# Last FFN layer of a two-layer perceiver: the first gate product is issued ahead of the row sums, and GpSimd's scale expansions are issued one unit ahead until the third product

## The chip, the cores and the metric

The kernel runs on 8 cores of one Trainium2 chip, the same program on each. Core c works on batch entry c // 2 and, in the last layer, on one half of the 64 rows of that entry. No core waits for another. The metric is the device time in microseconds of the slowest core.

## What is computed

The reference runs two layers on x (4 batches x 64 rows x 1024): cross attention, self attention and an FFN in each, every one behind a layer norm and with a residual sum. Everything ahead of the last FFN is outside the change. The last FFN has weights in 4 bits with a scale and a zero point per group of 128 rows:

```
def _dequant(qweight, scales, qzeros, g_idx):
    w = (qw[:, None, :] >> shifts[None, :, None] & MAXQ).reshape(-1, qweight.shape[1])
    z = ((qz[:, :, None] >> shifts[None, None, :] & MAXQ) + 1).reshape(qzeros.shape[0], -1)
    return (w.astype(scales.dtype) - z[g_idx].astype(scales.dtype)) * scales[g_idx]
Wg, Wu, Wd = (_dequant(...) for gate, up, down)      # 1024x2752, 1024x2752, 2752x1024
h = jax.nn.silu(xf @ Wg) * (xf @ Wu)
x = x + h @ Wd
```

## The kernel before

**The stream ahead of it.** SyncE streams 98 chunks of float32 weights (1 MB each, some smaller loads beside them) through a ring of 9 slots. TensorE multiplies them as they land. The last 16 chunks are the dense projection of the second self attention (`dense`, helper line 185). Then no weight is loaded any more: the 9 ring slots become 18 half slots (NW = 18), in which the FFN's dequantised weights are made.

**The units of the last FFN.** Gate and up are cut into 48 units (NP), the down projection into 24 more (NI = 72). A gate or up unit is (j, m, q): j is one of the 8 positions in a packed word, m is gate (0) or up (1), q = 0, 1 or 2 the part of the columns. A unit's weights are made in three steps. TensorE expands the group scales of the unit over 128 rows with a one-hot matrix (`expand(i)`, line 990 for gate and up, 996 for down; 2 matmuls of 512 columns, or 4 of 176 for q = 2), into a pair of PSUM banks. Then the codes are multiplied with the expanded scales into a ring half slot (128x1024 float32, or 128x704 for q = 2). VectorE does that straight from PSUM for two units in three (line 1627). Every third unit, from 12 on, is GpSimd's (line 663): ScalarE first copies its codes (`keep_codes`, line 1297) and its expanded scales (`keep_scale`, line 1302) to SBUF, as GpSimd multiplies from there. So E18, E21, E24, E27 ... below are expansions for GpSimd, the others for VectorE.

**Who waits for what.** The semaphores around the change are:
- `expand(i)` of a VectorE unit waits until the VectorE unit two before it is made (`weight_vec`; these units take two pairs of banks in turn); of a GpSimd unit until ScalarE has copied the scales of the GpSimd unit before it (`scale_kept`, one pair of banks).
- Unit i (i at or above 18) is written only when the unit 18 below it has been used by a product: VectorE and GpSimd wait for `gu_used` to reach i - 17.
- VectorE also runs the extractions of the down weights' 4-bit codes (`unpack_down`, line 1611, 128x1024 int32 in SBUF), ahead of units 20, 24, 28, 32, 36 and 40.
- Product t takes units t - 1 and t for q = 1, and unit t alone for q = 2 (line 1078; 4 products, each a float32 matmul in two passes, so x8 in the trace, of 512 or 176 columns). I call them P1, P2, P4, P5, P7, ... by t. P1 adds 2 to `gu_used`, P2 adds 1, P4 adds 2 and so on.

**The order on TensorE around the change.** It is written out by hand: keep-warm matmuls and the layer norm's swap (line 1003, 207); the turn of the rows (32 small matmuls, line 1021) into banks 4 and 5; E16 and E17; a wait for the two copies of the turned rows (`xj_act` by ScalarE, line 1313, `xj_dve` by VectorE, line 1645); the row sums per group (32 small matmuls, line 1033), which VectorE scales by -1 (line 1649, `xs_ready`); then, in a loop over t, `expand_below(limit)` and the product. `expand_below` issues expansions up to a limit that moves with t, and those of GpSimd's units up to POOL_AHEAD = 3 units further. P2 also waits for `xs_ready`, which the zero point products (line 1057) need.

The order that comes out is, up to P7 (before, then after the change):

```
before  turn E16 E17 [copies] sums E18 E21 E19 P1 E20 [xs] P2 E24 E22 P4 P5 E23 E27 P7
after   turn E16 [copies] P1 E17 E18 sums E19 E20 E21 [xs] P2 E24 E22 P4 P5 E23 E27 P7
```

Of the kernel before, what the change touches and what calls it, by code (L numbers as in the profile page):

```python
# [49 lines left out]
INTER, PACK = 2752, 8  # L50
# [8 lines left out]
SOWN = S // 2  # L59
# [49 lines left out]
def build(nc, a, y_d):  # L109
    with ExitStack() as ctx:  # L110
# [6 lines left out]
        V, A, M, G = nc.vector, nc.scalar, nc.tensor, nc.gpsimd  # L117
# [4 lines left out]
        xT = sb("xT", [P, KT, S], F32)  # L122
# [36 lines left out]
        def bank(i, n=1):  # L159
            return ps[:, i:i + n, :].rearrange("p b c -> p (b c)")  # L160
# [244 lines left out]
        def key_block(q):  # L405
# [57 lines left out]
        xj_done, xj_act, xj_dve, xs_done, xs_ready, spread_vec, spread_pool, code_kept, scale_kept, weight_vec, weight_pool, unpacked, gu_used = sems(  # L463
            "xj_done xj_act xj_dve xs_done xs_ready spread_vec spread_pool code_kept scale_kept weight_vec weight_pool unpacked gu_used")
# [6 lines left out]
        UNIT_ITEMS = [(e + 2 * b, m, q) for m in range(2) for e in range(2) for b in range(4) for q in range(3)]  # L471
        DOWN_ITEMS = [(e + 2 * b, rb) for e in range(2) for rb in range(3) for b in range(4)]
        NP, NI = len(UNIT_ITEMS), len(UNIT_ITEMS) + ND


        NW = 2 * NF
        xs_block, down_block, hs_block = bank(5)[:, 256:256 + SOWN], bank(3)[:, 256:512], bank(2)[0:32, 0:SOWN]
        LEAD, EARLY = 3, 4
# [6 lines left out]
        def w_pair(i):  # L485
            return w_slot(i).rearrange("p (h n) -> p h n", h=2)

        def w_four(i):
            w = PIECES[1][1]
            return w_slot(i)[:, 0:4 * w].rearrange("p (b i n) -> p b i n", b=2, i=2)  # L490

        POOL_FIRST = 12
        POOL_UNITS = [i for i in range(POOL_FIRST, NI - 3) if i % 3 == 0]
        POOL_NO = {i: n for n, i in enumerate(POOL_UNITS)}
# [16 lines left out]
        def made(eng, i):  # L511

            if i in POOL_NO:
                eng.wait_ge(weight_pool, POOL_NO[i] + 1)
            else:
                eng.wait_ge(weight_vec, VEC_NO[i] + 1)
# [29 lines left out]
        def gu_bank(m, q):  # L546
            return bank(((4, 5), (2, 3))[m][q])

        def tile(c):
            return slice(SOWN * c, SOWN * (c + 1))  # L550
# [115 lines left out]
        def _(_m):  # L666

            for k in range(KT):
                M.wait_ge(split_lo_done, SPLIT_AT[FIRST["kvx"] + k // 2, k % 2])
                for n in range(4):  # L670
                    ins = kv_steps(n, (k,))
# [24 lines left out]
            for b in range(4):  # L696
                ins = M.transpose(bank(0)[:, b * P:(b + 1) * P], qrow0[:, b * P:(b + 1) * P], ident[:])
            ins.then_inc(qk_turned, 1)
            M.wait_ge(rot_done, 2)
            for j in range(KV0):  # L700
                ins = M.transpose(bank(1 if j < 4 else 4)[:, j % 4 * S:(j % 4 + 1) * S], krow0[0:S, j * P:(j + 1) * P],
                                  ident[0:S, 0:S])
# [6 lines left out]
            for b in range(4):  # L709
                for h in range(2):  # L710
                    ins = M.matmul(bank(2, 2)[half(h), b * 256:(b + 1) * 256], qT0[:, b * P + h * S:b * P + (h + 1) * S],
                                   kblk[:, 4 * h + b].rearrange("p h c -> p (h c)"), start=True, stop=True,
                                   skip_group_check=True)
# [4 lines left out]
            for i in range(8):  # L718
                ins = M.transpose(bank(i // 4)[:, i % 4 * P:(i % 4 + 1) * P],
                                  prob0[:, 2 * i:2 * i + 2, :].rearrange("p h c -> p (h c)"), ident[:])  # L720
# [5 lines left out]
            for h in range(2):  # L726
                for i in range(8):
                    j, o = 4 * h + i // 2, i % 2
                    ins = M.matmul(bank(2 + h)[half(o), j % 4 * S:(j % 4 + 1) * S], vblk[:, j, :], pT0[:, i, h * S:(h + 1) * S],
                                   start=True, stop=True, skip_group_check=True)  # L730
# [15 lines left out]
            for k in range(KT):  # L746
                for h in range(2):
                    ins = M.matmul(bank(1)[half(h), 0:8], xT_of(k), gate0[:, k, :], start=(k == 0), stop=(k == KT - 1),
                                   skip_group_check=True)
# [6 lines left out]
            for w in range(2):  # L756
                for h in range(2):
                    ins = M.matmul(bank(1 + w)[half(h), :], routeT[0:8, 0:S], scales0[0:8, w, h * HALF:(h + 1) * HALF],
                                   start=True, stop=True, skip_group_check=True)
# [56 lines left out]
            for k in range(KT):  # L816
                for pi, (a_, w) in enumerate(PAIRS):
                    for h in range(2):
                        ins = M.matmul(bank(4)[half(h), :], (xTh, xTl)[a_][:, k, :],  # L819
                                       wkv[w][:, k, (1 - h) * HALF:(2 - h) * HALF], start=(k == 0 and pi == 0),  # L820
                                       stop=(k == KT - 1 and pi == 2), skip_group_check=True)
# [5 lines left out]
            for h in range(KVX):  # L827
                ins = M.transpose(bank(5)[:, h * S:(h + 1) * S], krow3[64:128, h * P:(h + 1) * P], ident[64:128, 64:128])
# [143 lines left out]
            def expand(i):  # L972

                if i in POOL_NO:
                    if POOL_NO[i] >= 1:
                        M.wait_ge(scale_kept, POOL_NO[i])
                    if i == GATE_FREE:
                        M.wait_ge(sil_done, 2)
                elif VEC_NO[i] >= 2:
                    M.wait_ge(weight_vec, VEC_NO[i] - 1)  # L980
                b = expand_bank(i)
                if i < NP:
                    j, m, q = UNIT_ITEMS[i]
                    table = slice((m * PACK + j) * P, (m * PACK + j + 1) * P)
                    for part in range(2 if q == 2 else 1):
                        w = PIECES[q // 2][1]
                        c0 = (PIECES[1][0] if q == 2 else 0) + part * w
                        for h in range(2):
                            r = slice(64 * (q % 2) + 32 * h, 64 * (q % 2) + 32 * h + 3 * GROUPS[0])
                            ins = M.matmul(bank(b + h)[:, part * w:(part + 1) * w], hot[r, table], s3[r, m, c0:c0 + w],  # L990
                                           start=True, stop=True, skip_group_check=True)
                else:
                    t, rows, _, _ = down_tile(i - NP)
                    for h in range(2):
                        r = slice(64 * h, 64 * h + 3 * GROUPS[1])
                        ins = M.matmul(bank(b + h)[0:rows, :], hotd[r, t * P:t * P + rows], s3d[r, :], start=True, stop=True,  # L996
                                       skip_group_check=True)
                ins.then_inc(spread_pool if i in POOL_NO else spread_vec, 1)

            def keep_warm(out, n):  # L1000

                for _ in range(n):
                    M.matmul(out, identh[:], hot[:, 0:out.shape[1]], start=True, stop=True, skip_group_check=True)
# [8 lines left out]
                    expand(i)  # L1012


            keep_warm(bank(5)[:, 256:512], 7)
            ln_swap(5)
            keep_warm(bank(WD_BANK)[:, 0:256], 13)
            M.wait_ge(ln_rows, 6)
            for j in range(PACK):
# [3 lines left out]
                                   own[half(h), tile(h)], start=True, stop=True, skip_group_check=True)  # L1023
                if j % 4 == 3:
                    ins.then_inc(xj_done, 1)
            for i in range(NW - 2, NW):
                expand(i)
            M.wait_ge(xj_act, 1)
            M.wait_ge(xj_dve, 1)
            M.wait_ge(rows_set, 1)  # L1030
            for m in range(2):
                for j in range(PACK):
                    ins = M.matmul(xs_block[group_rows(m)], hotT[:, m * PACK + j, 0:8], xT[:, j, 0:SOWN],
                                   start=(j == 0), stop=(j == PACK - 1), skip_group_check=True)
            ins.then_inc(xs_done, 1)
            POOL_AHEAD = 3
            vec_next, pool_next = [NW], [next(i for i in POOL_UNITS if i >= NW)]

            def expand_below(limit):

                while vec_next[0] < min(limit, NI) or pool_next[0] < min(limit + POOL_AHEAD, NI - 3):
                    if vec_next[0] in POOL_NO:
                        vec_next[0] += 1
                    elif pool_next[0] < min(limit, vec_next[0]) + POOL_AHEAD and pool_next[0] < NI - 3:
                        expand(pool_next[0])
                        pool_next[0] += 3
                    else:
                        expand(vec_next[0])
                        vec_next[0] += 1

            def zero_products(m, q):

                q0, w = PIECES[q]
# [6 lines left out]

            for t in range(NP):

                expand_below(min(NP + EARLY, max(NW + 2 + 3 * t // 4, t + LEAD)))
                j, m, q = UNIT_ITEMS[t]
                if q == 0:
                    continue
                if q == 1:
                    made(M, t - 1)
                made(M, t)
                if t == 2:  # L1070
                    M.wait_ge(xs_ready, 2)
                if t == NP // 2 + 1:
                    M.wait_ge(scale_kept, pools_below(GATE_FREE))
                if t % 24 in (13, 17):
                    zero_products(m, q - 1)
                for c in range(4):
                    w = w_four(t)[:, c % 2, c // 2] if q == 2 else w_pair(t - 1 + c // 2)[:, c % 2]
                    ins = M.matmul(gu_bank(m, q - 1)[tile(c), 0:w.shape[1]], xT[:, j, 0:SOWN], w, start=(j == 0),  # L1078
                                   stop=(j == PACK - 1), skip_group_check=True)
                ins.then_inc(gu_used, 3 - q)  # L1080
            expand_below(NP + EARLY)
            for n in range(6):
                jl, (r0, rows) = n // 3, RB[n % 3]
# [11 lines left out]
            for u in range(ND):  # L1095
                t, rows, n, c = down_tile(u)
# [697 lines left out]
```

## Time and profile before

| | us |
|---|---|
| time before, median of 2 runs | 477.8 (477.42 to 478.18) |
| time of the profiled execution | 478.17 |
| its span on the slowest core (core 4) | 476.4 |
| spans of the 8 cores | 469.7 to 476.4 |

The profile is of one execution. The time counted for that execution is 1.77 us more than its span, for what lies around the first and the last instruction. The slowest core decides the time; cores 0, 4 and 6 lie within 0.8 us of each other, the others 2.6 us or more below the slowest. The span starts at 0 on each core; all times of rows below are microseconds from there. PE is TensorE, DVE is VectorE, ACT is ScalarE, POOL is GpSimd.

### The profile page before, as it was taken

The numbers are of one execution on the slowest core, as the hardware profiler recorded it, in microseconds if no ns is written. First come the engines' busy times: TensorE is split into PE (matmuls) and PEld (weight loads), VectorE is DVE, ScalarE is ACT, GpSimd is POOL, SyncE is SP. The second block draws the span as 40 slices with busy tenths as digits, with TensorE's granted clock in tenths as the row PEclk, the third lists the DMA queues.
The fourth block names the chain that finished last, engine by engine and source line by source line (L and its number), as shares of the span: only waits on it lengthen the run. The fifth ranks groups of instructions, "written<-read, shape, count | busy, mean of one in ns | idle before, by whom it ended". The sixth has DMA issues, their size and how long they took to land.

```text
span 476.4 us, 7575 instructions; the slowest of 8 cores (469.7 to 476.4 us)
## 1 busy us (share of the span) xinstructions
PE 427.1 (90%) x3181; PEld 207.0 (43%) x3203; DVE 257.2 (54%) x416; ACT 166.8 (35%) x295; POOL 81.9 (17%) x75
## 2 busy tenths in 40 slices
PE   0897999999999998999999996999997777899997
PEld 0562844835644433655555562333342213322331
DVE  2579235676731112855555535113678575598666
ACT  3475122223111124544444431025330103576460
POOL 0000000000015657700000000000000001487371
PEclk9998999999999999999999997999999999799999
DMA  8999999629279999997444558999999997000000
GB/s 226 323 334 264 337 342 340 209 74 295 75 206 292 307 292 334 339 338 258 177 178 177 177 190 274 274 316 341 338 343 343 349 337 221 1 1 3 1 1 12
DMA packets 17669, 110.05 MB, mean 231 GB/s; under 512 B 3363, under 2 KB 3795, under 8 KB 5195
## 3 DMA queue, kind: packets, MB, share of 16 engines
q1 hardware_dynamic: 17107, 105.60, 67.5%
q0 software_dynamic: 528, 3.97, 2.8%
q8 instruction: 25, 0.41, 0.4%
q14 instruction: 9, 0.07, 0.0%
HBM read 109.42 MB, written 0.13 MB: 230 GB/s over the span
## 4 chain that ended last, share of the span: by engine, by line
PE 58%; DMA 25%; DVE 10%; ACT 3%; issue 2%; SPq 2%; DVEq 0%; ACTq 0%
DMA ring<-in_stream 25%; PE ps L185 22%; PE ps L875 6%; PE ps L315 4%; PE ps L312 4%; PE ps L1078 4%; PE ps L865 3%; PE ps L799 3%; DVE ring L1627 2%; PE ps L1105 2%; DVE ring L1446 1%; PE ps L990 1%; PE ps L996 1%; PE ps L819 1%; DVE region_a L299 1%
## 5 line engine op out<-in xcount | busy, mean ns | idle before, releaser
L185 PE MATMUL ps<-ring,xT 128*64 128x512 f32 (+1 forms) x480 | 108.7, 600 | 4.2 <-ACT xT L242 3.5
L185 PEld LDWEIGHTS ps<-ring,xT 128*64 128x64 f32 x480 | 33.7, 141 | 63.8 <-issue 56.1
L663 POOL TENSOR_TENSOR ring<-xT_split,region_c 128x1024 f32<-128x1024 bf16 x10 | 21.7, 2174 | 213.0 <-ACT region_c L1302 205.8
L312 PE MATMUL ps<-region_a 128*128 128x256 bf16 x384 | 45.9, 277 | 13.1 <-DVE region_a L299 13.1
L312 PEld LDWEIGHTS ps<-region_a 128*128 128x128 bf16 x384 | 37.5, 100 | 22.2 <-DVE region_a L299 13.6
L1627 DVE TENSOR_TENSOR ring<-region_a,ps 128x1024 f32<-128x1024 uint8 (+1 forms) x36 | 37.1, 1067 | 17.5 <-PE ps L990 14.0
L315 PE MATMUL ps<-region_a 128*128 128x512 bf16 x184 | 43.8, 383 | 0.7 <-issue 0.5
L185 PE MATMUL ps<-ring,region_b 128*64 128x512 f32 x128 | 30.8, 604 | 11.4 <-DMA ring<-in_stream 11.4
L1241 ACT CAST region_a<-ps 128x512 bf16<-128x512 f32 (+1 forms) x48 | 21.4, 482 | 45.4 <-PE ps L865 45.4
L299 DVE TENSOR_TENSOR region_a<-ring,region_a 128x1024 bf16<-128x1024 f32 x16 | 19.0, 1222 | 22.6 <-ACT region_a L291 22.5
L185 PE MATMUL ps<-ring,region_a 128*64 128x512 f32 x128 | 30.8, 604 | 0.0
L875 PEld LDWEIGHTS ps<-region_b,region_a 128*128 128x128 bf16 (+1 forms) x432 | 24.1, 97 | 14.8 <-issue 9.7
L1543 DVE TENSOR_TENSOR region_a<-ps,region_a 128x512 bf16<-128x512 f32 (+1 forms) x48 | 23.6, 548 | 11.7 <-ACT region_a L1241 11.7
L875 PE MATMUL ps<-region_b,region_a 128*128 128x128 bf16 (+1 forms) x432 | 28.6, 219 | 0.8 <-DVE region_a L1543 0.8
L315 PEld LDWEIGHTS ps<-region_a 128*128 128x128 bf16 x192 | 18.6, 100 | 20.8 <-issue 2.1
L336 ACT CAST region_b<-ps 128x512 bf16<-128x512 f32 x16 | 9.1, 588 | 48.7 <-PE ps L312 25.8
L1078 PE MATMUL ps<-ring,xT 128*32 128x512 f32 (+1 forms) x256 | 25.3, 482 | 0.4 <-ACT region_b L1302 0.4
L630 POOL DMA_DIRECT2D stage<-in_s_gu x6 | 3.7, 611 | 125.8 <-DVE x L1485 124.6
L291 ACT CAST region_a<-ring 128x1024 bf16<-128x1024 f32 x16 | 16.1, 1044 | 22.7 <-DMA ring<-in_stream 22.7
L1627 DVE TENSOR_TENSOR ring<-region_b,ps 128x1024 f32<-128x1024 uint8 (+1 forms) x17 | 20.0, 1216 | 5.0 <-PE ps L996 4.9
L799 PE MATMUL ps<-region_b,region_c 128*128 128x512 bf16 x82 | 20.5, 379 | 0.7
L341 DVE TENSOR_TENSOR region_b<-ps,region_b 128x512 bf16<-128x512 f32 x16 | 10.7, 686 | 19.2 <-ACT region_b L336 19.2
(210 smaller groups left out, 557.6 us busy)
## 6 DMA issues: line engine op xcount, KB each, us to landing
ring<-in_stream SPq DMA_DIRECT2D x96, 1024.0 KB, 17.3
region_a<-in_qw POOLq DMA_DIRECT2D x1, 2752.0 KB, 16.3
ring<-in_stream SPq DMA_DIRECT2D x4, 512.0 KB, 8.5
region_b<-in_qd SPq DMA_DIRECT2D x1, 1024.0 KB
stage<-in_s_gu POOLq DMA_DIRECT2D x6, 144.0 KB, 8.2
region_b<-in_qd SPq DMA_DIRECT2D x1, 352.0 KB
x<-in_x SPq DMA_DIRECT2D x1, 256.0 KB, 10.0
region_c<-in_bias SPq DMA_DIRECT2D x1, 256.0 KB
```

The costliest lines, as they stand in the source:

```text
L185: ins = M.matmul(out[half(h), 0:n], lhs(c * kts + k), w[:, k, h * n:(h + 1) * n], start=(first and k == 0), stop=(last and k == kts - 1), ...
L291: A.copy(split_target(name, i)[0][:, c], slot(g)[:, c]).then_inc(split_hi_done, 1)
L299: V.tensor_tensor(lo[:, c], slot(g)[:, c], hi[:, c], ALU.subtract).then_inc(split_lo_done, 1)
L312: ins = M.matmul(out[:, hh * 256:(hh + 1) * 256], wkv[w][:, k, head * P:(head + 1) * P], ctxT[a_][:, c % 2, k, :], start=(f and hh == 0), ...
L315: ins = M.matmul(out, ctxT[a_][:, c % 2, k, (r - 2) * P:(r - 1) * P], wkv[w][:, k, 512:1024], start=f, stop=l, skip_group_check=True)
L663: G.tensor_tensor(w_slot(i)[0:rows], code_sb[n % 2][0:rows], scale_sb[n % 2][0:rows], ALU.mult).then_inc(weight_pool, 1)
L799: ins = M.matmul(bank(2 * (n % 2) + q), qx[a_][:, 2 * n:2 * n + 2, :].rearrange("p h t -> p (h t)"), kx[w][:, n // 4, q * 512:(q + 1) * 51 ...
L875: ins = M.matmul(pv_block, pTx[a_][0:rows, kt, :], vx[w][0:rows, kt, (n // 4) * P:(n // 4 + 1) * P], start=(kt == 0 and pi == 0), stop=(kt ...
L1078: ins = M.matmul(gu_bank(m, q - 1)[tile(c), 0:w.shape[1]], xT[:, j, 0:SOWN], w, start=(j == 0), stop=(j == PACK - 1), skip_group_check=True)
L1241: A.copy(pTx[0][0:rows, 4 * q:4 * q + k, :], key_block(q).rearrange("p (k c) -> p k c", k=k)).then_inc(px_hi, 1)
L1543: V.tensor_tensor(pTx[1][0:rows, 4 * q:4 * q + k, :], key_block(q).rearrange("p (k c) -> p k c", k=k), pTx[0][0:rows, 4 * q:4 * q + k, :], ...
L1627: V.tensor_tensor(out, code, scale_of(i), ALU.mult).then_inc(weight_vec, 1)
```

## The change

P1 is taken out of the loop and issued right behind the wait for the two copies of the turned rows; E17, E18 and the row sums come behind it. Until the third product index (t up to 2) the expansions of GpSimd's units are issued one unit ahead and not three, so that E21 comes behind E19 and E20. The body of a product becomes the function `gate_up`. Nothing is added or removed: all matmuls, copies and waits are there before and after. From t = 3 on the order is the same. The queues of the other engines keep their order.

```
--- before.py
+++ after.py
@@ -1012,6 +1012,33 @@
                     expand(i)
 
 
+            POOL_AHEAD = 3
+            vec_next, pool_next = [NW], [next(i for i in POOL_UNITS if i >= NW)]
+
+            def expand_below(limit, ahead=POOL_AHEAD):
+
+                while vec_next[0] < min(limit, NI) or pool_next[0] < min(limit + ahead, NI - 3):
+                    if vec_next[0] in POOL_NO:
+                        vec_next[0] += 1
+                    elif pool_next[0] < min(limit, vec_next[0]) + ahead and pool_next[0] < NI - 3:
+                        expand(pool_next[0])
+                        pool_next[0] += 3
+                    else:
+                        expand(vec_next[0])
+                        vec_next[0] += 1
+
+            def gate_up(t):
+
+                j, m, q = UNIT_ITEMS[t]
+                if q == 1:
+                    made(M, t - 1)
+                made(M, t)
+                for c in range(4):
+                    w = w_four(t)[:, c % 2, c // 2] if q == 2 else w_pair(t - 1 + c // 2)[:, c % 2]
+                    ins = M.matmul(gu_bank(m, q - 1)[tile(c), 0:w.shape[1]], xT[:, j, 0:SOWN], w, start=(j == 0),
+                                   stop=(j == PACK - 1), skip_group_check=True)
+                ins.then_inc(gu_used, 3 - q)
+
             keep_warm(bank(5)[:, 256:512], 7)
             ln_swap(5)
             keep_warm(bank(WD_BANK)[:, 0:256], 13)
@@ -1023,31 +1050,18 @@
                                    own[half(h), tile(h)], start=True, stop=True, skip_group_check=True)
                 if j % 4 == 3:
                     ins.then_inc(xj_done, 1)
-            for i in range(NW - 2, NW):
-                expand(i)
+            expand(NW - 2)
             M.wait_ge(xj_act, 1)
             M.wait_ge(xj_dve, 1)
+            gate_up(1)
+            expand(NW - 1)
+            expand_below(NW, 1)
             M.wait_ge(rows_set, 1)
             for m in range(2):
                 for j in range(PACK):
                     ins = M.matmul(xs_block[group_rows(m)], hotT[:, m * PACK + j, 0:8], xT[:, j, 0:SOWN],
                                    start=(j == 0), stop=(j == PACK - 1), skip_group_check=True)
             ins.then_inc(xs_done, 1)
-            POOL_AHEAD = 3
-            vec_next, pool_next = [NW], [next(i for i in POOL_UNITS if i >= NW)]
-
-            def expand_below(limit):
-
-                while vec_next[0] < min(limit, NI) or pool_next[0] < min(limit + POOL_AHEAD, NI - 3):
-                    if vec_next[0] in POOL_NO:
-                        vec_next[0] += 1
-                    elif pool_next[0] < min(limit, vec_next[0]) + POOL_AHEAD and pool_next[0] < NI - 3:
-                        expand(pool_next[0])
-                        pool_next[0] += 3
-                    else:
-                        expand(vec_next[0])
-                        vec_next[0] += 1
-
             def zero_products(m, q):
 
                 q0, w = PIECES[q]
@@ -1060,24 +1074,17 @@
 
             for t in range(NP):
 
-                expand_below(min(NP + EARLY, max(NW + 2 + 3 * t // 4, t + LEAD)))
-                j, m, q = UNIT_ITEMS[t]
-                if q == 0:
+                expand_below(min(NP + EARLY, max(NW + 2 + 3 * t // 4, t + LEAD)), POOL_AHEAD if t > 2 else 1)
+                _, m, q = UNIT_ITEMS[t]
+                if q == 0 or t == 1:
                     continue
-                if q == 1:
-                    made(M, t - 1)
-                made(M, t)
                 if t == 2:
                     M.wait_ge(xs_ready, 2)
                 if t == NP // 2 + 1:
                     M.wait_ge(scale_kept, pools_below(GATE_FREE))
                 if t % 24 in (13, 17):
                     zero_products(m, q - 1)
-                for c in range(4):
-                    w = w_four(t)[:, c % 2, c // 2] if q == 2 else w_pair(t - 1 + c // 2)[:, c % 2]
-                    ins = M.matmul(gu_bank(m, q - 1)[tile(c), 0:w.shape[1]], xT[:, j, 0:SOWN], w, start=(j == 0),
-                                   stop=(j == PACK - 1), skip_group_check=True)
-                ins.then_inc(gu_used, 3 - q)
+                gate_up(t)
             expand_below(NP + EARLY)
             for n in range(6):
                 jl, (r0, rows) = n // 3, RB[n % 3]
```

## Rows read from the trace of the kernel before

**Rows 1.** The page: its head

```profile
span 476.4 us, 7575 instructions; the slowest of 8 cores (469.7 to 476.4 us)
```

**Rows 2.** The chain that ended last, core 4: start us, us, what

```profile
409.65 1.02 ACT region_c L1302
...
416.17 1.11 DVE ring L1627 x2
```

**Rows 3.** Timeline, core 4, TensorE: start, us, work [idle before]

```profile
405.13 2.11 PE L1021 MATMUL ps<-own,ln 64*64 64x32 f32 x32 [0.17 <-DVE ln L222]
...
407.68 1.39 PE L1033 MATMUL ps<-xT,region_c 128*8 128x32 f32 x32
...
410.72 0.61 PE L990 MATMUL ps<-region_c,region_a 24*128 24x512 bf16 x4 [1.11 <-ACT region_c L1302]
...
411.26 1.94 PE L1078 MATMUL ps<-ring,xT 128*32 128x512 f32 x8
...
413.54 0.82 PE L1078 MATMUL ps<-ring,xT 128*32 128x176 f32 x8
...
414.29 0.81 PE L990 MATMUL ps<-region_c,region_a 24*128 24x512 bf16 x4
...
415.02 1.36 PE L1078 MATMUL ps<-ring,xT 128*32 128x512 f32 x16
...
416.86 0.32 PE L990 MATMUL ps<-region_c,region_a 24*128 24x176 bf16 x4 [0.47 <-DVE ring L1627]
...
417.55 0.39 PE L990 MATMUL ps<-region_c,region_a 24*128 24x512 bf16 x2 [0.37 <-ACT region_c L1302]
...
417.87 1.06 PE L1078 MATMUL ps<-ring,xT 128*32 128x512 f32 x8
```

**Rows 4.** Timeline of the same stretch, the other engines

```profile
407.29 0.29 DVE L1645 COPY xT<-ps 128x128 f32<-128x128 f32 x1 [1.42 <-PE ps L1021]
...
408.02 1.03 ACT L1297 CAST xT_split<-region_a 128x1024 bf16<-128x1024 uint8 x1
...
413.31 2.14 POOL L663 TENSOR_TENSOR ring<-xT_split,region_c 128x1024 f32<-128x1024 bf16 x1 [5.80 <-PE ps L1078]
413.32 1.22 DVE L1627 TENSOR_TENSOR ring<-region_a,ps 128x1024 f32<-128x1024 uint8 x1 [3.29 <-PE ps L1078]
...
415.92 2.81 DVE L1627 TENSOR_TENSOR ring<-region_a,ps 128x704 f32<-128x704 uint8 x3
```

**Rows 5.** Windows, core 4: length, busy PE, PEld, DVE, ACT, POOL, clock, DMA

```profile
408.00:409.00 1.00, 1.00 (x27) 0.90 (x23) 1.00 (x2) 1.00 (x2) 0.00 (x0) 0.51 0.00 0
...
414.00:415.00 1.00, 1.00 (x12) 0.21 (x4) 1.00 (x2) 0.00 (x0) 1.00 (x1) 0.58 0.00 0
```

**Rows 6.** Timeline, core 2: turn of the rows, P1, end of the up products

```profile
401.55 2.11 PE L1021 MATMUL ps<-own,ln 64*64 64x32 f32 x32 [0.17 <-DVE ln L222]
...
406.84 1.06 PE L1078 MATMUL ps<-ring,xT 128*32 128x512 f32 x8
...
443.63 0.93 DVE L1655 TENSOR_TENSOR region_b<-region_b,ps 128x512 f32<-128x512 f32 x2 [1.14 <-PE ps L1078]
```

**Rows 7.** Timeline, core 4: GpSimd's products and VectorE's extractions

```profile
416.20 2.15 POOL L663 TENSOR_TENSOR ring<-region_c,region_b 128x1024 f32<-128x1024 bf16 x1 [0.75 <-PE ps L1078]
...
418.65 0.68 DVE L1611 TENSOR_SCALAR region_b<-region_b 128x1024 int32<-128x1024 int32 x1
...
421.30 2.14 POOL L663 TENSOR_TENSOR ring<-region_c,region_b 128x1024 f32<-128x1024 bf16 x1
421.33 2.67 DVE L1611 TENSOR_SCALAR region_b<-region_b 128x1024 int32<-128x1024 int32 x1
```

**Rows 8.** Timeline, core 4, later: a wait of TensorE, and the end of the up products

```profile
430.24 0.32 PE L990 MATMUL ps<-region_c,region_a 24*128 24x176 bf16 x4 [0.58 <-DVE ring L1627]
...
448.91 0.94 DVE L1655 TENSOR_TENSOR region_b<-region_b,ps 128x512 f32<-128x512 f32 x2 [1.14 <-PE ps L1078]
```

**Rows 9.** Windows, core 4: the same columns, one long stretch

```profile
416.20:448.90 32.70, 30.68 (x340) 8.07 (x332) 27.65 (x26) 19.88 (x22) 23.84 (x11) 1.00 0.01 2
```

## The prediction

> **What bounds the kernel now.** I read the page's head first: the slowest core spans 476.4 us [rows 1], and its execution counts 478.17, so 1.77 us lie around the span. The change touches only the start of the last FFN, so I went from the chain of waits to the timeline of that stretch. The reader is to see that the chain passes from engine to engine there: at 409.65 it is ScalarE's copy of E18's scales, at 416.17 VectorE's product [rows 2]. TensorE's own rows say why. Behind the row sums (407.68, 1.39 us) comes E18, and then E21 stands in front of P1. E21 waits for ScalarE to copy E18's scales, 1.11 us of idle time, and P1 starts only at 411.26 although units 0 and 1 have long been made [rows 3]. VectorE and GpSimd may not write units 19 and 18 before P1 has freed units 1 and 0: both start at 413.31 and 413.32, after 3.29 and 5.80 us of idle time [rows 4]. That late start comes back on TensorE: E23 waits 0.47 us for VectorE's unit 20, and E27 0.37 us for the copy of unit 24's scales [rows 3].
>
> In the same stretch TensorE's granted clock is 0.51 in the window from 408, the lower level (1.2 GHz), after the 32 small matmuls of the turn; it is 0.58 in the window from 414, so it rises some 0.35 us before 415 [rows 5]. P1 takes 1.94 us there [rows 3], and 1.06 us on core 2, at the upper level (2.4 GHz) [rows 6].
>
> From 416.2 to 448.9 TensorE is busy 30.68 of 32.70 us, at full clock [rows 9]. So it leaves little to catch up: a product that starts earlier there ends the kernel earlier, as long as VectorE keeps up. The end of that stretch is marked by VectorE's product at line 1655 [rows 8].
>
> **The change, part by part.** No instruction and no DMA is added or removed; the queues of SyncE, GpSimd, ScalarE and VectorE keep their order. What changes is the order of TensorE's first dozen groups. I follow it on core 4, with the clock low between the same two instants.
>
> *P1.* VectorE's copy of the turned rows ends at 407.29 + 0.29 = 407.58 [rows 4]. P1 starts at 407.65 in place of 411.26. The first 0.35 us run at the upper clock, a third of 1.06; the other two thirds are 1.28 of 1.94. End: 409.3.
>
> *E17, E18, row sums.* A pair of expansions at the low clock takes 0.6 to 0.8 us [rows 3]; E17 and E18 were not beside each other before, and I take 1.05 for both. E18 is out at 410.35, and its scales are copied at 411.35, by the copy's 1.02 us [rows 2]. The sums, wholly at the low clock, take a bit more than 1.39: 1.5. They end at 411.85. VectorE scales them in 0.4, so `xs_ready` comes at 412.3.
>
> *E19, E20, E21.* Three expansions by the same rows: 1.0 us, to 412.85. E21's wait for E18's scales (411.35) is over by then, so the 1.11 us are gone. P2 follows at 412.85, where it was at 413.54, and needs 0.75.
>
> *What is late next.* E24 waits for ScalarE's copy of E21's scales, and E21 now comes later than before: 412.85 + 1.02 = 413.9. The copy of unit 21's codes (1.03 us [rows 4]) is done at 412.4, ahead of it. So E24 and E22 run from 413.9 to 414.65, and P4 starts at 414.65 instead of 415.02 [rows 3]. At this point only 0.37 us are left of P1's 3.6: the wait has moved from E21 to E24.
>
> *What comes behind P4.* VectorE makes unit 17 only after E17, at 409.75 in place of about 408.9; nobody needs it before E20. It then makes unit 19 at 412.35 instead of 413.32. GpSimd makes unit 18 at 411.4 instead of 413.31, until 413.55. The extraction behind unit 19 starts at 413.5 and takes 0.68 [rows 7], and unit 20 (0.88) is done at 415.1, where it was at 416.80, the first third of the three products from 415.92 [rows 4]. P4 and P5 take 1.36 and end at 416.0, so E23 no longer waits its 0.47. ScalarE copies the codes of unit 24 at 413.9 and its scales by 415.95, so E27 doesn't wait its 0.37 either. P7 then starts 0.37 + 0.47 + 0.37 = 1.2 us earlier: at 416.65 in place of 417.87.
>
> *VectorE's lead.* Unit 22 needs P4's end, 415.7, and began at 416.8 before: 1.1 us earlier. Unit 23 needs E23: 1.0 us earlier. TensorE's lead is 1.2, VectorE's 1.0, and TensorE still waits for VectorE later, 0.58 us at 430.24 [rows 8]. So the smaller lead reaches the end: **1.0 us**.
>
> *Bounds.* From below: if both waits behind P5 came back, the lead would be P4's 0.37. From above: 1.2 us, and 0.58 more if the wait at 430.24 goes too, 1.8. I take 1.0, as each of its steps has a row near it.
>
> *The port of VectorE and GpSimd.* The extraction takes 0.68 us alone. The one at 421.33, issued 0.03 us behind GpSimd's product at 421.30, takes 2.67: it stood until that product was over (423.44) and ran then [rows 7]. That is 1.99 us of VectorE. In the changed order VectorE reaches the extraction ahead of unit 24's place at about 417.75. GpSimd's product of unit 21 starts at P4's end, 415.7, and ends at 417.85; its next, unit 24, is free to start at once, since P7 ends at 417.7. Before, there were 0.70 us between these two products and the extraction fitted in. I count no gain and no loss here, since the extraction is issued 0.1 us ahead of unit 24's product.
>
> The Trainium skill ("SBUF — State Buffer", section "Who interferes with whom") states that the two engines' shared port pair goes to whoever issues first, for the whole instruction. By that rule the trace agrees at 421.30, and the sum stays where it is as long as VectorE is first; where GpSimd is first it is the slower rival below.
>
> *The sum.* For the profiled execution: 478.17 - 1.0 = 477.17. Its own time is 0.37 above the median of the runs shown, so by the median 477.8 - 1.0 = **476.8 us**, 0.2% less. About 2% is what a measurement of this kernel can tell from no change, so this counts as no change.
>
> **The rivals.**
>
> *The lead is lost on the way (no gain).* What speaks for it: P4 leads by only 0.37, and TensorE's clock need not rise where it did. With P1 drawn forward, the stretch of small matmuls (E17, E18, sums) lies behind it, and the low clock could last beyond 414.65. P4 and P5 (1.36) would then take about 1.94 / 1.06 times as long, 2.5 us, 1.1 more, and eat the lead of 1.2. Against it: TensorE has fewer idle spots than before up to there. Time: 477.7.
>
> *The clock stays up or comes back sooner (more gain).* Core 2 never had the low clock there. From the turn of the rows to line 1655 it took 443.63 - 401.55 = 42.08 us [rows 6], core 4 448.91 - 405.13 = 43.78 [rows 3, 8]: 1.70 us. P1's wide matmuls now stand between two groups of small ones, which speaks for it. Against it: the clock fell before P1's new place could count for much, and three cores are within a microsecond of being the slowest, so all would have to be spared. With half to all of it, 476.8 - 0.85 to 476.8 - 1.7: 475.1 to 476.0, middle 475.5. The wait at 430.24 going (0.58) gives nearly the same.
>
> *The port turns (slower).* GpSimd's product of unit 24 gets the port ahead of the extraction at about 417.75. It decides if that product starts before the extraction is issued, and my margin is 0.1 us. VectorE then stands for 1.99 us more. It had a lead of 1.0, so it is 1.0 us behind the kernel before, and as TensorE already waits for it at 430.24, that comes through: 477.8 + 1.0 = 478.8. It needs that the old collision at 421.33 stays as well; if one only takes the place of the other, VectorE keeps its lead from there on. That is what speaks against it.
>
> **How the numbers follow.** Forecast, 476.3 to 477.3: chance 0.46. Lead lost, 477.4 to 478.0: 0.22. Clock or later wait better, 475.1 to 476.2: 0.20. Port turned, above 478.2: 0.12. The two runs shown differ by 0.76 us, so I add about 0.3 on either side. The range 475.4 to 478.4 holds the forecast, all of the lost lead and most of the better clock, and leaves out the bulk of the port case and the extreme of the better one, together under 0.2. None of the cases reaches 2% (9.6 us): faster 0.01, within 2% 0.98, slower 0.01; the two hundredths are for something that I have not seen.
>
> **What would show it.** In the changed kernel, counted from the start of the turn of the rows (405.13 here): P1 at +2.5 us (before +6.1), GpSimd's unit 18 at +6.3 (before +8.2), VectorE's unit 19 at +7.2 (before +8.2), P4 at +9.5 with a wait of E24 for ScalarE (before +9.9), no wait of E23 and E27, P7 at +11.5 (before +12.7), line 1655 at +42.8 (before +43.8), and from there to the end the same time as before. P4 earlier by much more than 0.4 would say that E24's wait is not what I think. A waiting E23 or E27 would make the carry wrong, and a 2.7 us extraction at about +13 would be the port. A granted clock that falls or rises at other places relative to the turn speaks for one of the clock cases, and then single cores must be compared with cores at the same clock.

## The result, and the profile after

The changed kernel takes 475.52 us against 477.68 us before (medians of 25 and 24 runs), a ratio of 0.9954 (0.9938 to 0.9969). That is 2.2 us less where 1.0 was forecast. It is within 2%, as was forecast. The first profiled execution took 476.9 us; its slowest core, 4, is not a typical one, as the windows show. In some executions the cores of one die (0 to 3, or 4 to 7) are longer at a lower clock; the ratios leave these out, and of the profiled executions below only that of e2 is one.

The timeline of core 0 of the changed kernel, TensorE and two products of the other engines; line 1048 is the turn, 1038 a product, 1062 the sums, 990 expansions, 1634 VectorE's product, 1618 its extraction, 1662 the end of the up products:

```profile
403.25 2.11 PE L1048 MATMUL ps<-own,ln 64*64 64x32 f32 x32 [0.17 <-DVE ln L222]
...
405.80 1.06 PE L1038 MATMUL ps<-ring,xT 128*32 128x512 f32 x8
...
407.26 0.99 PE L1062 MATMUL ps<-xT,region_c 128*8 128x32 f32 x32
...
408.19 0.64 PE L990 MATMUL ps<-region_c,region_a 24*128 24x512 bf16 x8
...
408.56 2.15 POOL L663 TENSOR_TENSOR ring<-xT_split,region_c 128x1024 f32<-128x1024 bf16 x1 [2.93 <-ACT region_c L1309]
408.73 1.22 DVE L1634 TENSOR_TENSOR ring<-region_a,ps 128x1024 f32<-128x1024 uint8 x1
408.76 0.51 PE L1038 MATMUL ps<-ring,xT 128*32 128x176 f32 x8
...
410.30 0.40 PE L990 MATMUL ps<-region_c,region_a 24*128 24x512 bf16 x4 [1.03 <-ACT region_b L1309]
410.63 1.36 PE L1038 MATMUL ps<-ring,xT 128*32 128x512 f32 x16
...
412.80 0.39 PE L990 MATMUL ps<-region_c,region_a 24*128 24x512 bf16 x2 [0.37 <-ACT region_c L1309]
...
413.12 1.06 PE L1038 MATMUL ps<-ring,xT 128*32 128x512 f32 x8
...
413.90 0.68 DVE L1618 TENSOR_SCALAR region_b<-region_b 128x1024 int32<-128x1024 int32 x1
...
414.30 2.29 POOL L663 TENSOR_TENSOR ring<-xT_split,region_c 128x1024 f32<-128x1024 bf16 x1 [0.35 <-PE ps L1038]
...
416.58 2.67 DVE L1618 TENSOR_SCALAR region_b<-region_b 128x1024 int32<-128x1024 int32 x1
...
425.50 0.32 PE L990 MATMUL ps<-region_c,region_a 24*128 24x176 bf16 x4 [0.58 <-DVE ring L1634]
...
444.08 0.94 DVE L1662 TENSOR_TENSOR region_b<-region_b,ps 128x512 f32<-128x512 f32 x2 [1.14 <-PE ps L1038]
```

The reader is to see three things. P1 stands right behind the turn, 2.55 us after its start, and takes 1.06 us: full clock. The wait in front of E21 is gone, and one of 1.03 us in front of E24 has come, for ScalarE's copy of E21's scales. The waits of E27 (0.37), of VectorE's extraction for GpSimd (2.67 us) and of TensorE later (0.58) are as before [rows 3, 7, 8]. From the turn to the end of the up products it is 444.08 - 403.25 = 40.83 us, where core 2 had 42.08 before [rows 6].

Core 2 of the kernel before, also at full clock, had more waits on TensorE up to P7 than core 4 shows:

```profile
409.31 0.39 PE L990 MATMUL ps<-region_c,region_a 24*128 24x512 bf16 x2 [0.39 <-DVE ring L1627]
409.62 1.36 PE L1078 MATMUL ps<-ring,xT 128*32 128x512 f32 x16
411.56 0.32 PE L990 MATMUL ps<-region_c,region_a 24*128 24x176 bf16 x4 [0.57 <-DVE ring L1627]
...
412.58 1.07 PE L1078 MATMUL ps<-ring,xT 128*32 128x512 f32 x8
```

P4 and P5 (409.62) came 8.07 us after the turn's start (401.55), and P7 (412.58) 11.03.

Core 4 of the same execution, the slowest:

```profile
404.00 2.11 PE L1048 MATMUL ps<-own,ln 64*64 64x32 f32 x32 [0.17 <-DVE ln L222]
...
406.55 1.94 PE L1038 MATMUL ps<-ring,xT 128*32 128x512 f32 x8
...
412.85 0.62 PE L990 MATMUL ps<-region_c,region_a 24*128 24x512 bf16 x4 [0.36 <-ACT region_b L1309]
...
413.39 2.52 PE L1038 MATMUL ps<-ring,xT 128*32 128x512 f32 x16
```

The windows of both cores (length, busy PE, PEld, DVE, ACT, POOL, clock, DMA). First core 0, then core 4:

```profile
406.00:407.00 1.00, 1.00 (x14) 0.19 (x6) 1.00 (x1) 0.99 (x3) 0.00 (x0) 1.00 0.00 0
...
410.00:411.00 1.00, 0.70 (x8) 0.26 (x12) 1.00 (x1) 0.46 (x2) 0.70 (x1) 1.00 0.00 0
```

```profile
406.00:407.00 1.00, 0.88 (x8) 0.33 (x10) 0.72 (x2) 0.99 (x3) 0.39 (x1) 0.67 0.00 0
410.00:411.00 1.00, 1.00 (x28) 0.90 (x24) 0.06 (x1) 1.00 (x2) 0.46 (x1) 0.50 0.00 0
416.00:417.00 1.00, 1.00 (x10) 0.28 (x10) 1.00 (x2) 0.00 (x0) 1.00 (x1) 0.71 0.00 0
```

On core 4 the clock is at 1.2 GHz from about 406.3 to 416.6; on core 0 it stays at 2.4. I call such a stretch at the lower level a fall. In the 7 us before the one of core 4 TensorE was never idle for more than 0.18 us, so a fall doesn't need a long idle time. Of the 8 cores, 6 are as core 0 (40.82 to 40.85 us), one has a fall of 3.4 us (42.05), and core 4 one of 10.2 us (43.64). Before it was 1 of 8 at full clock (42.08), the others 42.90 to 44.13. So the eight cores of one execution already show two gains: 1.25 us at the same clock, and more cores at full clock. The rest of the study asks whether the second is real and what makes it.

From the end of the up products on nothing differs: 24.96 us to the start of ScalarE's last instruction on nearly all cores of all kernels.

### The profile page after: what moved, and what is told of

It is laid out like the page before. It is cut to its first block, busy times and chain, and to the rows that moved or that the text cites. A ratio compares the mean times of both kernels' runs of the same rounds, so it can differ in the third digit from the quotient of the medians.

```text
span 475.1 us, 7575 instructions; the slowest of 8 cores (466.6 to 475.1 us)
## 1 busy us (share of the span) xinstructions
PE 428.0 (90%) x3181; PEld 208.0 (44%) x3203; DVE 256.5 (54%) x416; ACT 166.9 (35%) x295; POOL 82.0 (17%) x75
## 4 chain that ended last, share of the span: by engine, by line
PE 70%; DMA 13%; DVE 10%; ACT 3%; issue 2%; SPq 1%; DVEq 0%
PE ps L185 25%; DMA ring<-in_stream 13%; PE ps L312 8%; PE ps L315 7%; PE ps L875 6%; PE ps L1038 4%; PE ps L865 3%; PE ps L799 3%; DVE ring L1634 2%; PE ps L1112 2%; DVE ring L1453 1%; PE ps L990 1%; DVE region_a L299 1%; PE ps L996 1%; PE ps L819 1%
## 5 line engine op out<-in xcount | busy, mean ns | idle before, releaser
L185 PE MATMUL ps<-ring,xT 128*64 128x512 f32 (+1 forms) x480 | 106.0, 589 | 1.1 <-ACT xT L242 1.1
L312 PE MATMUL ps<-region_a 128*128 128x256 bf16 x384 | 47.2, 282 | 17.0 <-DVE region_a L299 15.1
L315 PE MATMUL ps<-region_a 128*128 128x512 bf16 x184 | 44.9, 390 | 0.9 <-issue 0.7
L1038 PE MATMUL ps<-ring,xT 128*32 128x512 f32 (+1 forms) x256 | 26.4, 503 | 0.5 <-ACT region_b L1309 0.3
L663 POOL TENSOR_TENSOR ring<-region_c,region_b 128x1024 f32<-128x1024 bf16 (+1 forms) x9 | 19.4, 2151 | 10.7 <-ACT region_b L1309 7.5
```

Of the source, the lines that this page charges most:

```text
L185: ins = M.matmul(out[half(h), 0:n], lhs(c * kts + k), w[:, k, h * n:(h + 1) * n], start=(first and k == 0), stop=(last and k == kts - 1), ...
L312: ins = M.matmul(out[:, hh * 256:(hh + 1) * 256], wkv[w][:, k, head * P:(head + 1) * P], ctxT[a_][:, c % 2, k, :], start=(f and hh == 0), ...
L315: ins = M.matmul(out, ctxT[a_][:, c % 2, k, (r - 2) * P:(r - 1) * P], wkv[w][:, k, 512:1024], start=f, stop=l, skip_group_check=True)
L663: G.tensor_tensor(w_slot(i)[0:rows], code_sb[n % 2][0:rows], scale_sb[n % 2][0:rows], ALU.mult).then_inc(weight_pool, 1)
```

## The experiments

Three numbers are read from each profile: line 1655 (1662, ...) counted from the start of the turn, on cores at full clock and as a mean over the 8 cores, and how many cores have a fall behind the turn. "Fall at 2.4 us" means that it begins that long after the turn's start. The ratio is to the kernel before; all of them are within 2% of it. All of it in one table:

| kernel | full clock, us | mean of cores, us | cores that fall | ratio (95%) |
|---|---|---|---|---|
| before, 3 profiles (first, e1, e6) | 42.08 | 43.23 | 16 of 24 | 1 |
| the change, 2 profiles (first, e5) | 40.83 | 41.20 | 4 of 16 | 0.9954 (0.9938 to 0.9969), 0.9956 (0.9933 to 0.9978) |
| e2, P1 early alone | 40.83 | 40.92 | 1 of 8 | 0.9938 (0.9900 to 0.9976) |
| e3, one ahead alone | 40.95 | 41.58 | 3 of 8 | 0.9954 (0.9922 to 0.9986) |
| e4, wide dummies, old order | 43.30 | 44.37 | 4 of 8 | 1.0013 (0.9973 to 1.0052) |
| e7, E21 waits ahead of the sums | 41.50 | 43.27 | 5 of 8 | 1.0050 (1.0022 to 1.0079) |
| e9, the same, wait filled | 41.52 | 42.50 | 5 of 8, short | 0.9987 (0.9961 to 1.0013) |
| e10, old order, wait filled | 42.10 | 42.48 | 2 of 8, short | 0.9979 (0.9960 to 0.9999) |
| e8, e11, one ahead up to t = 4 | 40.83 | 41.42 | 4 of 16 | 0.9930 (0.9908 to 0.9951), 0.9959 (0.9934 to 0.9985) |

The mean over the cores fell by 2.03 us with the change, 0.42% of 477.7, and the ratio says 0.46%. For e9 it is 0.73 us (0.15% against 0.13%), for e10 0.75 (0.16% against 0.21%). It does not go with the time everywhere: e2 has 0.48% against 0.62%, e3 0.35% against 0.46%, e4 is longer by 0.24% against 0.13%, and e7's mean is as before (43.27 against 43.23) while its ratio says 0.50% slower.

Eight cores of one execution are few, but the span and the granted clock of each core are on record for every execution. From them a core's time at the low clock can be estimated over the whole execution, as twice the missing share of the clock times the span. Means per core against the kernel before on the same chip, with one standard error:

| kernel | time at the low clock, us | span, us | executions |
|---|---|---|---|
| e5, the change | -3.2 +- 0.9 | -2.1 +- 0.4 | 10 and 19 |
| e7, E21 waits ahead of the sums | +3.4 +- 1.5 | +1.1 +- 0.5 | 8 and 19 |
| e9, the same, wait filled | -3.4 +- 0.5 | -1.0 +- 0.3 | 11 and 28 |
| e10, old order, wait filled | -4.4 +- 0.4 | -0.9 +- 0.3 | 10 and 28 |
| e1, before against itself | -0.6 +- 0.9 | -0.4 +- 0.2 | 14 and 35 |
| e2, P1 early alone | -3.4 +- 0.7 | -2.2 +- 0.2 | 13 and 35 |
| e3, one ahead alone | -2.9 +- 0.7 | -1.6 +- 0.3 | 13 and 35 |
| e4, wide dummies, old order | -3.8 +- 0.7 | +0.6 +- 0.3 | 12 and 35 |

The last four rows are of cores 0 to 3 alone. So the order issued on TensorE does change how long it is at the low clock, and both parts of the change do it, each alone.

**e1 and e6, the kernel before again.** No edit.

> The kernel before, unchanged, as a second look at TensorE's clock behind the turn of the rows. In its first profile 7 of 8 cores fell to the lower level there (one for 3.4 us, four for some 6.8 us, two for 10.2 us) and one did not; from the turn to line 1655 it took 42.08 us at full clock and 42.90 to 44.13 us else. Theory (the low clock belongs to this order): again at least 5 of 8 cores fall, mean from the turn to line 1655 43.2 to 44.0 us. Rival (luck of that one execution): 0 to 3 cores fall, mean below 42.8 us. Ratio to the kernel before 0.999 to 1.001 in either.

Ratio 1.0005 (0.9961 to 1.0048). 4 of 8 fell, mean 42.95 us: between what the two theories asked for, so this profile leaves it undecided.

> The kernel before once more, one look, only for its clock: so far 11 of 16 cores fell, for 3.4, 6.8 or 10.2 us. Theory: 3 to 7 of 8 fall, those that fall within 3.4 us of the turn's start for 6.8 us or more, and a core at full clock takes 42.1 us. Rival (the falls have nothing to do with the order): 0 to 2 fall, or falls of 3.4 us only.

5 of 8 fell: one 2.4 us after the turn's start, for 6.8 us; three at 4.4 to 4.5 us, also for 6.8 us (and once more at 18.1 to 18.2); one at 5.4 us, for 3.4 us. This time the theory held. The cores at full clock took 42.08 us again. Falls are common with this order, and their count differs from one execution to the next.

**e5, the change again.** No edit.

> The changed kernel, unchanged, as a second look at its clock. Its first profile had 6 of 8 cores at full clock from the turn on, each with line 1655 at 40.83 to 40.85 us, one low for 3.4 us (42.05) and one for 10.2 us (43.64). Theory (order and clock each give a part): at least 5 of 8 cores at full clock, no fall that begins about 5.3 us after the turn's start, where two of the sixteen cores of the order before began one. Rival (luck): 4 or more cores low, as often as with the order before. Ratio 0.994 to 0.997.

Ratio 0.9956 (0.9933 to 0.9978), 2 of 8 fell, 2.6 and 3.0 us behind the turn's start, and none later in this stretch. The theory held.

**e2, only the place of P1.**

```
-                expand_below(min(...), POOL_AHEAD if t > 2 else 1)
+                expand_below(min(...))
```

> Of the change only the place of the first gate product; GpSimd's expansions again three units ahead from t = 0, so E21 comes ahead of E19 and E20 (E18 still ahead of the sums). Theory (P1's place is what counts; E21 now waits for a copy that the sums hide): the same as the whole change, ratio 0.9945 to 0.9970, from the turn to line 1655 40.7 to 41.0 us on cores at full clock, E24 still waiting about 1.0 us for ScalarE, since the copy of unit 21's scales follows the cast of its codes either way. Rival (the one-unit-ahead rule carries a good part): ratio above 0.9975.

40.83 us at full clock, the change's own number to the hundredth. E21 waits 0.19 us, as the sums hide the copy it needs, and E24 0.88 instead of 1.03. Its count of falls is of one profile and weak; the full-clock number isn't touched by that. Once P1 is early, no run shows a gain from the one-ahead rule.

**e3, only the one-ahead rule.** The kernel before with `expand_below(limit, ahead)` and 1 for t up to 2; P1 stays behind the sums.

> Of the change only the one-unit-ahead rule up to t = 2; P1 stays behind the sums, but E21 no longer stands in front of it. Theory (two parts, order and clock): at full clock P1 comes at +4.2 us after the start of the turn instead of +5.3, E23 may still wait for VectorE, and line 1655 comes at +41.1 to +41.4 us instead of +42.1; the clock still falls on about half of the cores, since the turn and the sums stay beside each other; ratio 0.996 to 0.999. Rival A (this wait alone was the whole cost): the same as the whole change, 0.9945 to 0.996. Rival B (P1's place is needed): ratio 0.9985 or more.

At full clock 40.95 us, better than the 41.1 to 41.4 expected, and ratio 0.9954: rival A came closer than my theory. Its core 1:

```profile
401.14 2.11 PE L1021 MATMUL ps<-own,ln 64*64 64x32 f32 x32 [0.17 <-DVE ln L222]
...
403.69 0.98 PE L1033 MATMUL ps<-xT,region_c 128*8 128x32 f32 x32
404.61 0.77 PE L990 MATMUL ps<-region_c,region_a 24*128 24x512 bf16 x4
405.31 1.06 PE L1078 MATMUL ps<-ring,xT 128*32 128x512 f32 x8
...
407.97 0.40 PE L990 MATMUL ps<-region_c,region_a 24*128 24x512 bf16 x4 [0.68 <-ACT region_b L1302]
408.29 1.36 PE L1078 MATMUL ps<-ring,xT 128*32 128x512 f32 x16
410.03 0.32 PE L990 MATMUL ps<-region_c,region_a 24*128 24x176 bf16 x4 [0.37 <-DVE ring L1627]
...
410.73 0.39 PE L990 MATMUL ps<-region_c,region_a 24*128 24x512 bf16 x2 [0.38 <-ACT region_c L1302]
411.05 1.06 PE L1078 MATMUL ps<-ring,xT 128*32 128x512 f32 x8
```

P1 comes at +4.17 us and P7 at +9.91, against +9.87 with the whole change. P1's further 1.6 us forward are given back by P4, which comes at +7.15 here and at +7.38 with the whole change; E23 then waits 0.37 us for VectorE here and not there. So at equal clock 1.13 of the 1.25 us come from taking E21's wait out of P1's way, and either part of the change does that alone. The time at the low clock went down here as well (the second table), though nothing stands between E17 and the sums: P1's place isn't needed for that part either.

**e4, wide dummies where P1 goes, in the old order.**

```
             M.wait_ge(xj_dve, 1)
+            keep_warm(bank(5)[:, 256:512], 10)
             M.wait_ge(rows_set, 1)
```

> The kernel before with 10 dummy matmuls of 256 columns (1.07 us at full clock, as long as P1) where the change puts P1; all else in its old place. Theory (wide matmuls between the turn and the sums keep the clock up, a part of the gain of its own): 0 to 3 of 8 cores fall to the lower level, and cores at full clock take 42.1 + 1.1 = 43.2 us from the turn to line 1655, the mean over the cores 43.2 to 43.5 against 43.6 before; ratio 0.998 to 1.001. Rival (the clock does not answer to what is issued there): 5 or more of 8 cores fall as before, mean 44.4 to 44.9 us, ratio 1.001 to 1.003.

4 of 8 fell, which is neither, and the mean of 44.37 us is at the rival's 44.4 to 44.9. The dummies cost 1.2 us at full clock (43.30), about as expected. Three of the four falls began at 2.5 to 2.8 us and ended by 6.2, and the fourth lasted 10.2 us; the ten that began by 3.3 us in the order before all lasted about 6.8 us or more. No fall began at 4.4 to 5.4 us. The ratio's interval is too wide to tell, and one profile is inconclusive on the number of falls. The second table does tell: 3.8 us less at the low clock than before, and a span only 0.6 us longer in spite of 1.2 us of dummies. That speaks for the theory, and E21's wait was left as it was.

**e7, P1 early, but E21's wait kept.**

```
-            expand_below(NW, 1)
+            expand_below(NW, 4)
```

> The change with E21 put in front of the sums, so that P1 is early but E21's wait for the copy of E18's scales is TensorE's again. Theory (the wait is what costs, wherever it stands): at full clock E21 waits about 0.7 to 0.9 us, P4 comes at about +8.0 us in place of +7.4, and line 1655 at 41.2 to 41.6 us in place of 40.83: a third to a half of the gain at full clock gone; ratio 0.995 to 0.998. Rival (only P1's place counts, E21's does not): 40.8 to 40.9 us and 0.9945 to 0.996.

At full clock the forecast held: 41.50 us, 0.67 more than the change and 0.58 less than before; E21's wait is 1.11 us, more than the 0.7 to 0.9 expected. But the kernel is slower than before, 1.0050 (1.0022 to 1.0079), which neither theory allowed. Its core 0, TensorE's timeline and then windows:

```profile
402.70 1.06 PE L1038 MATMUL ps<-ring,xT 128*32 128x512 f32 x8
...
405.35 0.39 PE L990 MATMUL ps<-region_c,region_a 24*128 24x512 bf16 x2 [1.11 <-ACT region_c L1309]
405.66 1.62 PE L1062 MATMUL ps<-xT,region_c 128*8 128x32 f32 x32
```

```profile
405.00:406.00 1.00, 0.66 (x10) 0.43 (x11) 0.05 (x1) 1.00 (x2) 0.54 (x1) 0.86 0.00 0
406.00:407.00 1.00, 1.00 (x28) 1.00 (x26) 0.00 (x0) 1.00 (x2) 1.00 (x1) 0.50 0.00 0
...
412.00:413.00 1.00, 1.00 (x16) 0.43 (x14) 1.00 (x2) 0.00 (x0) 1.00 (x1) 0.72 0.00 0
```

Idle time and sums stand side by side, and right there the clock falls, until about 412.6. Four cores fell between 4.8 and 7.2 us after the turn's start; a fifth fell at 2.6 us and stayed low until 16.3. Over all executions a core is 3.4 us longer at the low clock and its span 1.1 us longer than before. The time, which is that of the slowest core, grew by more, about 2.4 us; why by that much is not shown.

**e9, the same kernel with that wait filled.**

```
             expand_below(NW, 1)
+            keep_warm(bank(5)[:, 256:512], 10)
+            expand_below(NW, 4)
```

The edit is against the changed kernel; `keep_warm` issues the dummies.

> The kernel of e7 with TensorE's 1.11 us of waiting ahead of E21 filled by 10 dummy matmuls of 256 columns (1.07 us); order and waits else the same. e7 had line 1655 at 41.50 us on cores at full clock, 0.58 us before the kernel before, but 5 of 8 cores fell to the low clock, four of them 4.8 to 7.2 us after the turn's start, and the ratio was 1.005. Theory (it was the clock, lowered by idle time and sums side by side): 0 to 3 of 8 cores fall, none between 4.8 and 7.2 us, full-clock cores stay at 41.5 to 41.7 us, ratio 0.995 to 0.999. Rival (e7 was slower by its order, or by chance): still 4 or more fall, ratio 1.003 or more.

Ratio 0.9987 (0.9961 to 1.0013), apart from e7's interval, with the same order, the same time at full clock (41.52 us) and 1.27 us more of TensorE's work. Of its core 0:

```profile
402.95 1.27 PE L1003 MATMUL ps<-region_a,ident_bf 128*128 128x256 bf16 x10
404.15 0.39 PE L990 MATMUL ps<-region_c,region_a 24*128 24x512 bf16 x2
404.47 0.99 PE L1064 MATMUL ps<-xT,region_c 128*8 128x32 f32 x32
```

No core fell between 4.8 and 7.2 us. Five fell all the same, at 3.1 to 3.4 us, each for 3.4 us only: more than the theory allowed. So the filled wait takes away the later falls and the long ones, not those that begin behind the turn.

**e10, the old order with its wait filled.** In the kernel before, the dummies are put between E18 and E21: E18 is issued, then `keep_warm(bank(4)[:, 0:256], 10)`, then E21, E19 and P1.

> The kernel before with the 1.11 us of waiting between E18 and E21 filled by 10 dummy matmuls of 256 columns (1.07 us); the order is that before, so this is what the clock alone can give without the change. Theory: full-clock cores stay at 42.1 us; falls at 4.4 to 5.4 us vanish and early ones end after 3.4 us rather than 6.8 or 10.2, so the mean over the cores goes from 43.2 to 42.3 to 42.8 us, ratio 0.997 to 0.9995. Rival (the clock's part is nothing): ratio 1.000 to 1.002 and falls as before.

Ratio 0.9979 (0.9960 to 0.9999), mean 42.48 us, 2 of 8 fell, both early and for 3.4 us. The cores at full clock take 42.10 us, as before. Nothing moved in the order, and still 1.0 us is gained (the interval reaches from 0.05 to 1.9), with 4.4 us less at the low clock: that is what the clock alone gives in this order.

**e8 and e11, the one-ahead rule up to t = 4**, so that E24 comes behind P4.

```
-..., POOL_AHEAD if t > 2 else 1)
+..., POOL_AHEAD if t > 4 else 1)
```

> A try at a better version: the one-unit-ahead rule up to t = 4 in place of t = 2, so that E24 comes behind P4 and its wait for the copy of unit 21's scales (1.03 us) no longer holds P4. Theory: P4 then waits only for unit 19's spread banks (E22) and comes 0.3 us earlier, but E24 0.3 to 0.7 later, so E27 waits longer (0.7 to 1.0 in place of 0.37): line 1655 within 0.3 us of 40.83, ratio 0.994 to 0.997. Rival (E24's wait is carried to the end whole): line 1655 at 40.3 us or less.

> e8 once more, in more rounds: it had the ratio 0.993 (0.9908 to 0.9951), though its cores at full clock reach line 1655 at the same 40.83 us as the change. Theory (same work at the same clock, so the same time): ratio 0.9945 to 0.9965, as for the change. Rival (it is a better version): 0.991 to 0.994.

P4 comes at +7.08 us instead of +7.38, but P7 at +9.89, and line 1662 at 40.83 again: E27 waits for ScalarE about as before (0.39 us, not the 0.7 to 1.0 expected). The ratio was 0.9930 first and 0.9959 with more executions. The same time at the same clock speaks for no difference; it is not shown to beat the change.

## Why the prediction was right on the order and short on the clock

The result lies inside the stated range by only 0.12 us, and not in the forecast case (476.3 to 477.3) but in that of a rival. What each step did:

- *P1 right behind the copies*: +2.55 us, forecast +2.5. Right.
- *The wait moves from E21 to E24*: right, 0.36 us on core 4 and 1.03 at full clock. P4 on core 4 at +9.39, forecast +9.5. At full clock P4 led by 8.07 - 7.38 = 0.69 us, not by 0.37.
- *The waits behind P5 go*: E23's went (0.57 at full clock), E27's stayed (0.37 of 0.37). That step was wrong for the cores at full clock. Both errors nearly cancel, which is luck: P7 led by 11.03 - 9.87 = 1.16, forecast 1.2.
- *The lead is carried to the end*: right. The wait of 0.58 us stayed as it was and 0.1 went from a later one for ScalarE (0.44 to 0.35), so 1.25 us arrived at full clock; 1.0 was forecast, for VectorE's smaller lead, which was 1.15 at full clock (the product of unit 22 at +7.93 in place of +9.08). Where the clock is low for 10.2 us before and after, it was 44.13 - 43.64 = 0.5, and with one short fall 42.90 - 42.05 = 0.9, though that fall began at 5.4 us before and at 2.6 after. On core 4 itself the stretch went from 43.78 to 43.64 only, as its fall lasted 10.2 us where it had lasted 6.8: P4 and P5 took 2.52 us, the 2.5 of the rival in which the lead is lost.
- *The port*: no extra collision. The extraction ahead of unit 24 was issued 0.40 us before GpSimd's next product (413.90 and 414.30) and took its 0.68 us, where the margin was forecast at 0.1; the product took 2.29 us. The extraction 2.7 us later stood for 2.67 as before. As for the kernel before, "the extraction fitted in" is a little too much: it ran until 419.33 [rows 7], and the product of unit 24 started at 419.05 and took 2.29 us.
- *The end of the low clock before*: 0.58 in the window from 414 puts the rise 0.16 us before 415, and not 0.35, so the low stretch that the steps are built on ended 0.2 us later than I took it.
- *"I follow it on core 4, with the clock low between the same two instants"*: this is the step that failed. I kept the low clock as a given of the stretch. It is an answer to what TensorE is given there: 16 of 24 cores fell with the order before, 4 of 16 with the change, and over all executions of e5 a core is 3.2 us less at the low clock. The sum has no term for it. By the means over the cores of the profiles it is worth 2.03 - 1.25 = 0.8 us, by the mean spans of all executions 2.1 - 1.25 = 0.85; e10, another edit, gains 1.0 by it with the order untouched. The rival for it had 475.1 to 476.2 us at a chance of 0.20, and the result is 475.52. My argument against it, that every core near the slowest would have to be spared, weighed too much: 12 of 16 had no fall.

What stays open: why a turn of the same 32 matmuls is followed by a fall on some cores and not on others, and what decides how long it lasts. Long falls are not tied to E21's idle wait alone: of the 11 falls in the profiles of the change, e3, e8 and e11, which have no such wait, 4 lasted 10.2 us.

## What to carry to other kernels

Don't put an instruction that waits for another engine in front of one that everybody waits for and that is ready; hide its wait behind small work that must run anyway. When TensorE's clock falls in a stretch, count its level as part of what is changed, and read its price from the cores of one profile, which run the same program at different clocks. An idle microsecond beside a group of tiny matmuls can cost more than itself: in e7 it cost 0.67 us at equal clock against the change, and about 4.5 us in the time (an estimate from the ratios 1.0050 and 0.9956). So a reordering that is faster at equal clock can be slower on the whole.

## What the runs showed of the hardware that was not expected

- The same order, at equal clock 0.58 us faster than the kernel before, was 0.5% slower on the whole with 1.11 us idle beside the sums, and not told from it (0.9961 to 1.0013) with that time filled by dummies (e7, e9).
- In the order before, with its idle wait behind the sums, 13 of 16 falls lasted about 6.8 us or more; with such a wait filled (e9, e10) all 7 lasted 3.4 us.
- At full clock eight cores and several executions agree within 0.03 us over 40.8 us, so a difference of 0.12 us (e2 against e3) is readable there, which the whole time could never show.
